# Lag work laid out by steps, x in two gap-free tiles, and new stage orders

## The diff under test

- `g`, `mod`, `mods` and `temporal` lie by step (step, sequence, chunk) instead of by sequence. A lag is then one cut of 32j columns: PE, DVE and POOL read and write one contiguous run. PE's transposes (`g_rows`, `mod_turned`) need the order by sequence; they read the new copies `g_seq` and `mod_seq`, and ScalarE makes one from the other (`g_by_seq`, a third operation in `mod_high`).
- `xs` held x with a zero ahead of each sequence, 65 columns each; it becomes `xs` and `x_prev` (x one step later), 64 columns each, with two more copies on ScalarE in each pass.
- The small addition of epsilon ahead of the first norm goes from DVE to ScalarE.
- The weights of the last products have a tile of their own (`late`), so that GpSimd does not restore them from their parts ahead of the drain; the drain's first half uses `vbank` instead of `xbank`.
- `add_carried` writes each half of the channels on its own for i < 2: ten operations instead of six.
- The order of the stages changes on PE, DVE, ScalarE and GpSimd, in the full pass, the first, the last and the fill.

```diff
-    grows:0-1 n1:0 n2:0-1 yT:0-1 w1:0 carry:0-1 soma:0-1
+    n1:0 grows:0-1 n2:0-1 yT:0-1 w1:0 soma:0 carry:0-1 soma:1
...
-        xs = sb("xs", [P, 2, EH, SEQ, 1 + T], F32R)
+        xs = sb("xs", [P, 2, EH, TOK], F32R)
+        x_prev = sb("x_prev", [P, 2, EH, SEQ, T], F32R)
...
-        g = [sb(f"g{i}", [P, EH, HSEQ, HT]) for i in range(2)]
-        mod = [sb(f"mod{i}", [P, HSEQ, HT]) for i in range(2)]
-        mods = [sb(f"mods{i}", [P, 2, HSEQ, HT], F32R) for i in range(2)]
-        temporal = [sb(f"temporal{i}", [P, EH, HSEQ, HT]) for i in range(2)]
+        g = [sb(f"g{i}", [P, EH, TOK]) for i in range(2)]
+        mod = [sb(f"mod{i}", [P, TOK]) for i in range(2)]
+        mods = [sb(f"mods{i}", [P, 2, TOK], F32R) for i in range(2)]
+        temporal = [sb(f"temporal{i}", [P, EH, TOK]) for i in range(2)]
+        g_seq = sb("g_seq", [P, EH, HSEQ, HT])
+        mod_seq = sb("mod_seq", [P, HSEQ, HT])
...
-        late_raw = gate[:].rearrange("c a (k e) -> c a k e", e=E)
-        wt_raw, wo_raw = late_raw[:, 0, :, :], late_raw[:, 1, :, :]
-        late_full = xT[:].rearrange("c a (k e) -> c a k e", e=E)
-        wt, wo = late_full[:, 0, :, :], late_full[:, 1, :, :]
+        late = sb("late", [P, 2, EH, E])
+        wt, wo = late[:, 0, :, :], late[:, 1, :, :]
...
+        def by_step(ap, h, n=HSEQ):
+
+            blocks = ap.rearrange("c (p b k) -> c b k p", b=n, k=NI)
+            blocks = blocks if n < HSEQ else blocks[:, h * n // 2:(h + 1) * n // 2, :, :]
+            return blocks if h == 0 else blocks[:, ::-1, :, :]
+
+        def by_seq(ap):
+
+            return ap.rearrange("c (p b k) -> c b p k", b=HSEQ, k=NI)
...
-            return xbank[e] if h == 0 else vbank[(DRAIN.phases[1] + e) % RING]
+            return vbank[(DRAIN.phases[1] + 2 * h + e) % RING][:, 0:HALF]
...
-                bank = v_bank(s, name, j)[:].rearrange("c (b t) -> c b t", b=HSEQ)
+                bank = v_bank(s, name, j)
                 m = mod[s.par]
-                last = split_matmul(bank[:, :, NI * j:HT], lambda a: lagw[:, a, j, e * P:(e + 1) * P],
-                                    lambda a: mods[s.par][:, a, :, 0:NI * (L - j)])
+                last = split_matmul(bank[:, STEP * j:], lambda a: lagw[:, a, j, e * P:(e + 1) * P],
+                                    lambda a: mods[s.par][:, a, 0:STEP * (L - j)])
                 if s is FIRST and e == 0 and 0 < j < L // 2:
                     pe.wait_ge(act_const, act_step(f"far{j}"))
                 if 0 < j < L // 2:
-                    last = pe.matmul(bank[:, :, 0:NI * j], lagw_far[:, L - j - LAGS, e * P:(e + 1) * P], m[:, :, 0:NI * j],
+                    last = pe.matmul(bank[:, 0:STEP * j], lagw_far[:, L - j - LAGS, e * P:(e + 1) * P], m[:, 0:STEP * j],
                                      start=True, stop=True)
                 last.then_inc(dve_filled, 1)
...
+                    if e == 0:
+                        pe.wait_ge(x_prev_ready, 2 * (s.n + 2))
                     for k in range(EH):
-                        last = split_matmul(bank[:], lambda a: wg[:, a, 0, k, col], lambda a: xs[:, a, k, :, 0:T], False,
+                        last = split_matmul(bank[:], lambda a: wg[:, a, 0, k, col], lambda a: x_prev[:, a, k, :, :].rearrange("c b t -> c (b t)"), False,
...
-                                            g[s.par][:, e, 4 * p:4 * p + 4, :], ident[:])
+                                            g_seq[:, e, 4 * p:4 * p + 4, :], ident[:])
...
-                pe.wait_ge(restored, 1)
-                pe.wait_ge(stats2_done, 16 * (DRAIN.n - 1))
                 for e in range(EH):
                     for k in range(EH):
-                        last = pe.matmul(drain_bank(h, e)[:, 0:HALF], wt[:, k, e * P:(e + 1) * P],
-                                         flat(temporal[1 - DRAIN.par][:, k, h * HSEQ // 2:(h + 1) * HSEQ // 2, :]),
+                        last = pe.matmul(drain_bank(h, e), wt[:, k, e * P:(e + 1) * P],
+                                         temporal[1 - DRAIN.par][:, k, :].rearrange("c (p x) -> c p x", p=L)[:, :, h * STEP // 2:(h + 1) * STEP // 2],
                                          start=(k == 0), stop=(k == EH - 1))
                     last.then_inc(held_filled, 1)
 
...
-                heavy(lag_banks, 0, 0, 1)
+                front(front_n1)
+                heavy(lag_banks, 0, 0, 4)
+                heavy(mod_turned)
+                heavy(lag_banks, 0, 4, 5)
+                tail(tail_temporal, 0)
+                heavy(lag_banks, 0, 5, 6)
+                tail(tail_temporal, 1)
                 heavy(g_rows, 0)
-                heavy(lag_banks, 0, 1, 6)
-                tail(tail_temporal, 0)
-                heavy(mod_turned)
-                tail(tail_temporal, 1)
+                heavy(lag_banks, 0, 6, 8)
                 heavy(g_rows, 1)
+                heavy(lag_banks, 0, 8, 9)
+                heavy(lag_banks, 1, 0, 1)
+                front(front_mod)
                 heavy(states, 0)
-                front(front_n1)
-                heavy(lag_banks, 0, 6, 9)
-                heavy(lag_banks, 1, 0, 3)
                 tail(tail_out, 0)
-                front(front_mod)
-                heavy(states, 1)
+                heavy(lag_banks, 1, 1, 2)
                 tail(tail_out, 1)
-                heavy(lag_banks, 1, 3, 5)
+                heavy(lag_banks, 1, 2, 5)
                 front(front_gate, 0, 0)
                 front(front_gate, 0, 1)
-                heavy(states, 2)
+                heavy(states, 1)
+                tail(tail_yT, 0)
                 front(front_gate, 1, 0)
-                tail(tail_yT, 0)
                 front(front_gate, 1, 1)
                 tail(tail_yT, 1)
+                heavy(states, 2)
+                tail(tail_w1)
                 heavy(lag_banks, 1, 5, 7)
-                tail(tail_w1)
+                tail(tail_w2)
+                front(front_soma, 0)
                 heavy(lag_banks, 1, 7, 9)
-                tail(tail_w2)
                 heavy(carried, 0)
                 heavy(carried, 1)
+                front(front_soma, 1)
                 heavy(carried_T, 0)
                 heavy(carried_T, 1)
-                front(front_soma, 0)
                 heavy(carried_T, 2)
-                front(front_soma, 1)
...
+                if s.heavy:
+                    act.wait_ge(dve_filled, s.dve("modT") + 1)
                 for h in range(2):
                     act.wait_ge(act_filled, s.act("n2", h) + 1)
-                    act.activation(by_chunk_step(half_of(flat(mod[1 - s.par][:]), h), h),
+                    act.activation(by_chunk_step(half_of(flat(mod_seq[:]), h), h),
                                    in_time(a_bank(s, "n2", h)[:, 0:HALF]), ACT.Sigmoid, bias=bn2c).then_inc(act_taken, 1)
 
             def mod_high(s):
 
                 act.wait_ge(act_taken, s.act("n2", 1) + 1)
-                act.activation(mod[1 - s.par][:], mod[1 - s.par][:], ACT.Copy, bias=0.5).then_inc(mod_ready, 1)
+                act.activation(mod_seq[:], mod_seq[:], ACT.Copy, bias=0.5).then_inc(mod_seq_ready, 1)
+                act.wait_ge(mod_seq_ready, s.n + 2)
+                act.activation(by_seq(mod[1 - s.par][:]), mod_seq[:].rearrange("c b (p k) -> c b p k", k=NI), ACT.Copy)\
+                    .then_inc(mod_ready, 1)
                 act.wait_ge(mod_ready, s.n + 2)
-                act.activation(mods[1 - s.par][:, 0, :, :], mod[1 - s.par][:], ACT.Copy).then_inc(mods_high, 1)
+                act.activation(mods[1 - s.par][:, 0, :], mod[1 - s.par][:], ACT.Copy).then_inc(mods_high, 1)
 
             def x_high(s):
 
                 act.wait_ge(xT_loaded, 16 * (s.n + 2))
-                act.activation(xs[:, 0, :, :, 1:], xT[:].rearrange("c k (b t) -> c k b t", b=SEQ), ACT.Copy).then_inc(xs_high, 1)
+                act.activation(xs[:, 0, :, :], xT[:], ACT.Copy).then_inc(xs_high, 1)
+                act.activation(x_prev[:, 0, :, :, 1:], xT[:].rearrange("c k (b t) -> c k b t", b=SEQ)[:, :, :, :T - 1], ACT.Copy)\
+                    .then_inc(x_prev_ready, 1)
+
+            def x_prev_low(s):
+
+                act.wait_ge(xs_low, s.n + 2)
+                act.activation(x_prev[:, 1, :, :, 1:], xs[:, 1, :, :].bitcast(F32).rearrange("c k (b t) -> c k b t", b=SEQ)[:, :, :, :T - 1],
+                               ACT.Copy).then_inc(x_prev_ready, 1)
+
+            def g_by_seq(s):
+
+                if s.heavy:
+                    act.wait_ge(act_filled, s.act("grows", 1) + 1)
+                act.wait_ge(g_ready, EH * (s.n + 2))
+                for e in range(EH):
+                    last = act.activation(g_seq[:, e, :, :].rearrange("c b (p k) -> c b p k", k=NI), by_seq(g[1 - s.par][:, e, :]),
+                                          ACT.Copy)
+                last.then_inc(g_seq_ready, 1)
 
             def squares_of(m, h):
+                if m == 0 and h == 0:
+                    act.wait_ge(table_ready, 1)
                 if m or h:
```

(126 more changed lines are left out.)

205 lines of the change are left out of this document (102 added, 103 removed).

## What the kernel has to compute

```python
ctx = causal_ema(x, tau_ctx)
wg = sigmoid(concat([x, ctx]) @ Wg.T + bg)
gated = x * wg
h1 = gelu(x @ Wn1.T + bn1)
mod = 0.5 + sigmoid(h1 @ Wn2.T + bn2)            # 128 traces d
traces[d] = causal_ema(gated * mod[..., d], tau_raws[d])
temporal = einsum('dbtc,dc->btc', traces, softmax(blend, axis=0))
gate = sigmoid(temporal @ Wtemp.T + btemp)
soma = gelu(x @ Wsoma.T + bsoma)
x = x + layernorm((soma * gate) @ Wout.T) * gamma + beta
# second layer: an adapter chosen by the language of each sequence
h = relu(x @ W1[lang] + b1[lang]);  a = x + h @ W2[lang] + b2[lang]
x = x + layernorm(a) * gamma[lang] + beta[lang]
```

## The kernel as it stood

| | |
|---|---|
| median of 3 runs | 706.27 us (703.76 to 706.48) |
| profiled execution | 706.01 us, span 704.2 us |
| PE busy | 675.6 us (96%) |
| PEld busy | 540.7 us (77%) |
| DVE busy | 635.7 us (90%) |
| ACT busy | 340.3 us (48%) |
| POOL busy | 559.3 us (79%) |
| chain that ended last | PE 88%, DVE 5%, POOL 4%, ACT 1% |

### Its profile

One profiled execution on the slowest core, in us unless ns is written; L12 is line 12 of the kernel. 1 busy time (PEld: TensorE's weight loads), 2 busy tenths in 40 slices (PEclk: granted clock), 3 DMA queues, 4 the chain that ended last, 5 costly groups with the idle time before them and its releaser, 6 DMA issues.

```text
span 704.2 us, 16835 instructions
## 1 busy us (share of the span) xinstructions
PE 675.6 (96%) x5382; PEld 540.7 (77%) x5382; DVE 635.7 (90%) x1554; ACT 340.3 (48%) x628; POOL 559.3 (79%) x635
## 2 busy tenths in 40 slices
PE   7899999999999999999999999999999999999863
PEld 4777888787787878878787887878788787877742
DVE  5888999998999999999999999999999999999865
ACT  7735355354535635453563645356363545634212
POOL 5686978969797896978799697878969787896934
PEclk9999999999999999999999999999999999999978
DMA  4303233251433315243241524334152423414351
GB/s 137 91 1 107 77 99 113 54 163 60 133 104 86 125 51 161 61 135 102 83 132 51 159 64 135 88 86 145 46 160 67 129 86 83 155 47 120 94 135 56
DMA packets 79390, 70.12 MB, mean 100 GB/s; under 512 B 40616, under 2 KB 66995, under 8 KB 79303
## 3 DMA queue, kind: packets, MB, share of 16 engines
q1 hardware_dynamic: 79158, 68.92, 33.3%
q10 hardware_dynamic: 144, 0.13, 0.1%
HBM read 60.60 MB, written 8.42 MB: 98 GB/s over the span
## 4 chain that ended last, share of the span: by engine, by line
PE 88%; DVE 5%; POOL 4%; ACT 1%; issue 1%; DMA 0%; DVEq 0%; POOLq 0%; ACTq 0%
PE xbank L509 24%; PE vbank L509 22%; PE vbank L542 7%; PE vbank L715 7%; PE abank L509 6%; PE abank L734 4%; POOL temporal L1257 3%; PE abank L667 3%; PE xbank L675 2%; PE abank L594 2%; PE abank L625 2%; PE abank L660 2%; PE abank L741 2%; PE vbank L749 2%; PE abank L608 1%
## 5 line engine op out<-in xcount | busy, mean ns | idle before, releaser
L1257 POOL TENSOR_TENSOR temporal<-temporal,prod 128x480 f32<-128x480 f32 (+14 forms) x480 | 376.8, 785 | 107.5 <-DVE prod L1415 72.3
L509 PE MATMUL vbank<-mods,lagw 128*128 128x512 f32 (+8 forms) x864 | 221.0, 373 | 0.0
L509 PEld LDWEIGHTS vbank<-mods,lagw 128*128 128x128 f32 x864 | 141.2, 190 | 14.3 <-DVE blended L1549 5.8
L1413 DVE TENSOR_TENSOR prod<-vbank,g 128x480 f32<-128x480 f32 (+7 forms) x256 | 135.7, 530 | 3.6 <-POOL temporal L1257 0.9
L1549 DVE TENSOR_TENSOR blended<-vbank,bw 128x512 f32<-128x512 f32 x192 | 119.7, 677 | 4.5 <-PE vbank L715 4.5
L509 PE MATMUL xbank<-xs,wg 128*128 128x512 f32 x360 | 96.1, 408 | 0.0
L542 PE MATMUL vbank<-mod,lagw_far 128*128 128x32 f32 (+6 forms) x448 | 91.2, 285 | 0.0
L542 PEld LDWEIGHTS vbank<-mod,lagw_far 128*128 128x128 f32 x448 | 81.6, 191 | 4.8
L509 PEld LDWEIGHTS xbank<-xs,wg 128*128 128x128 f32 x360 | 64.3, 188 | 17.9 <-issue 5.0
L1006 ACT ACTIVATE gate<-abank,betc 128x512 f32<-128x512 f32 x30 | 20.5, 688 | 113.1 <-PE abank L660 113.1
L1280 POOL TENSOR_TENSOR rows<-y,rows 128x1024 f32<-128x1024 f32 x30 | 71.7, 2390 | 0.0
(11 more groups left out here) (147 smaller groups left out, 1111.7 us busy)
## 6 DMA issues: line engine op xcount, KB each, us to landing
rows<-table_with_beta SPq DMA_DIRECT2D x128, 192.0 KB, 3.3
w<-in_w SPq DMA_DIRECT2D x256, 64.0 KB, 2.6
xT<-in_xT SPq DMA_DIRECT2D x16, 512.0 KB, 3.9
xn<-in_x SPq DMA_DIRECT2D x16, 512.0 KB, 3.9
out_dram<-y SPq DMA_DIRECT2D x15, 512.0 KB, 3.9
blended<-in_wgT SPq DMA_DIRECT2D x1, 512.0 KB, 4.7
out_dram<-y SPq DMA_DIRECT2D x2, 256.0 KB, 2.2
blended<-in_wsT SPq DMA_DIRECT2D x1, 256.0 KB, 3.9
```

Source lines behind the costliest of these rows:

```text
L509: last = pe.matmul(out, w(a), x(b), start=start and i == 0, stop=stop and i == 2)
L1257: pool.tensor_tensor(to, to, frm, ALU.add).then_inc(lags_added, 1)
L1413: last = dve.tensor_tensor(to[:, :, NI * j:HT], bank[:, :, NI * j:HT], g[s.par][:, e, :, 0:HT - NI * j], ALU.mult)
```

## Forecast, written ahead of the run

PE was taken to bound the middle of the kernel, busy in 44.00 of 44 us. From 706.3 us, minus 8 for segments, minus 2.5 at the end, plus 1 for start and new waits, came about 697 us, range 689 to 707.

## On the chip

New time over old: 1.0723, so slower.

The changed kernel takes 754.4 us (median of 4 runs, 752.67 to 763.83) against 705.88 us before (703.76 to 706.48). The ratio is 1.0723, with a 95% interval of 1.0691 to 1.0755: 7% slower, not 1% faster. The profiled execution has a span of 752.5 us against 704.2.

What follows compares the result with a forecast made beforehand.

Steps and rivals of the forecast that it cites:

- gets shorter only where PE's own work does, or at the two ends: Middle of the kernel: PE, busy in 44.00 of 44 us, bounds a pass of 40 us.
- I take back 1 us for the start and for new waits: Start of the kernel and new waits from the reordering: 1 us added to the forecast time.
- The segments' price: PE's lag matmuls: contiguous runs save 0.04 us for each of 14 cut lags, 0.6 us a pass, 8 us over 14 passes.
- The gaps in x: PE's matmuls on x: removing the gaps gives next to nothing, since they already lie on the fitted line.
- DVE loses 0.6 us a pass to ScalarE and gets as much back: DVE in each pass: 0.6 us of work goes to ScalarE, about the same returns in four more operations.
- The end: Ahead of the drain: DVE's second norm of half 1 moves behind the last additions to temporal, 2.5 us off the path.
- The start: Start of the kernel: with new waits, it shares the 1 us added to the forecast time.
- The strongest way to the other side: Lag matmuls: weight switching costs the time, PE gains nothing; ScalarE copies delay gates 0.4 us a pass: 711 us; slower 0.12.

## Review

### Why the prediction was wrong

The prediction was 697 us in a range of 689 to 707; the kernel took 754.4. The main cause is the place of `front_n1`. The change moved it to the head of the pass on PE, which works through its list in order, while the load of the x that it reads (xT) still stood behind eight w1 loads on SyncE, and these behind the end of w1 on PE. That closes a loop: n1 to the end of w1 31.3 us, 9.6 us of issues, 3.8 us until xT has landed and n1 starts, 44.7 us in all, against 41.0 us in which PE was busy. Eleven of 13 like passes took 44.1 to 44.7 us, where before each took 41.3 (the 40 us of the prediction were 1.3 too low); the two others took 46.1 and 45.9 at a granted clock of 0.96. With xT alone loaded ahead of w1 in the changed kernel the wait of PE at n1 was gone and the kernel took 730.83 us.

How the 42.9 us that the 13 like passes lost divide (the span of the same 13 passes in each trace):

| kernel | 13 passes, us | step |
|---|---|---|
| changed kernel | 579.7 | |
| xT issued ahead of the w1 loads | 557.9 | -21.8 |
| and the low part of x made later on GpSimd (and copied later on ScalarE) | 547.3 | -10.6 |
| new layout with all orders of the full pass as before (xT behind the w1 loads again) | 540.3 | -7.0 |
| kernel before | 536.8 | -3.5 |

Some 3.4 us of the first step are the two passes at the lower clock; with xT ahead of w1 the granted clock over the 13 passes was 1.00.

Point by point:

- **A pass "gets shorter only where PE's own work does, or at the two ends".** No run spoke against this, but it was read as if a pass could not get longer either. PE busy in 44 of 44 us means that nothing it waits for comes late in this order. It says nothing of how much later things may come, or how much earlier PE may ask. That is the step that failed: the prediction took the reordering as free but for 1 us in all ("I take back 1 us for the start and for new waits"), and with the orders of the full pass put back 39.4 of the 42.9 us were gone. What was needed was one look at the producer: in the trace of before, xT was issued at 306.70 us, some 0.5 us after the head of the pass at 306.16, landed at 311.3, and n1 came at 316.32. With n1 at the head, an xT that lands 5 us behind the head could not be there in time.
- **The segments' price.** The prediction took 0.6 us a pass from lag matmuls with contiguous runs. With that alone put into the kernel before, ten of the 13 passes took 41.06 to 41.08 us against 41.28 to 41.36, 0.2 us a pass, some 3 us over the kernel instead of 8. The kernel took 701.92 us (ratio 0.993 to 0.9962). The term was sized from one group: three matmuls of 288 columns took 0.54 us, the line through 256 and 512 columns gave 0.45, and all of the 0.09 was put down to the segments. Contiguous, in the same place of the order, they took 0.50. So less than half of the distance to the line was the segments; what the rest is was not tested, and the same contiguous group took 0.53 and 0.40 us in two places of the changed kernel's pass. A cost that is read as the rest above a fitted line belongs to all that differs between the groups: here also the small float32 matmul that follows each lag group with a far part, which the groups on the line do not have.
- **The gaps in x.** Taking them out gave next to nothing, as forecast: 12 gate matmuls take 2.98 us after and 3.00 before.
- **DVE loses 0.6 us a pass to ScalarE and gets as much back.** It got more. The same product that makes g went from 416 to 623 ns when only the layout was new (four of them a pass, +0.8 us), `add_carried` became ten operations, and DVE's busy time in a pass rose from 38.6 to 39.5 us. The changed orders put GpSimd's low part of x near DVE's second residual. With xT ahead of w1 the two ran side by side, 473 ns became 769, and DVE had 40.5 us a pass. So with xT ahead of w1 the pass was 42.9 us and the chain 48% DVE: behind the first limit lay a second, and only 21.8 us came back. With the low part of x made later the residual took 552 ns and another 10.6 us came back. The Trainium skill, page "SBUF — State Buffer", section "SBUF: two separate sides", says that a VectorE operation with two inputs in SBUF and a GpSimd operation that reads SBUF exclude each other for a whole instruction; the trace agrees, the residual that began at 364.70 us under such a GpSimd operation took 1.27 us and ended at 365.97, after the other's end at 365.68.
- **The end.** The second norm of half 1 did move behind the last additions to temporal, and from the last `carried_T` to the end of the span the drain took 30.7 us instead of 33.1, 2.3 us against a forecast of 2.5. That it fits is partly chance. PE waited 2.65 us ahead of the drain's first matmuls instead of 5.95, and these 16 then ran in 3.7 us instead of 6.2, at a granted clock of 1.00 instead of 0.56; the rest of the drain took 3.5 us longer, at 0.66 instead of 0.91. In the three other kernels with this drain it took 28.9, 29.0 and 29.6 us.
- **The start** cost 3.3 us instead of making part of the 1 us taken back. With the old orders of the full pass the first pass still ended at 60.3 us, so this lies in the start's own orders or in the layout. Its size is not firm: with only the lag matmuls made contiguous the first pass ended 2.7 us sooner than before, at a granted clock of 1.00 from 20 to 30 us instead of 0.83. It was not taken apart further.
- **The strongest way to the other side** was named as lag matmuls that gain nothing and copies on ScalarE that hold up its gates by 0.4 us a pass, 711 us. The copies cannot be the 48 us: with layout, tiles and copies in and the old orders in the full pass the kernel took 712.35 us, ratio 1.0067 to 1.012, and ScalarE was busy in 24.5 of 41.4 us. That is 0.3 us a pass more than before, about the size that was named. How much of it is ScalarE's copies and how much DVE's 0.9 us is not separated.

With n1 moved to the head and nothing else, the kernel before went to 803.83 us, ratio 1.1348 to 1.1428. This is more than the whole change cost, because there w1 ends 35.3 us behind the start of n1: 1.7 us more are two lag groups that stand ahead of w1, 0.8 us is a wait for DVE, and some 1.5 us is the granted clock, 0.62 and 0.65 in the 4.5 us behind the two waits that were read. The changed orders had shortened the loop that they opened.

What stays open: the last 7.0 us of the orders, between the kernel with xT early and the low part of x late and the one with all of the full pass's old orders, were not divided among PE, DVE and ScalarE. In these passes PE and DVE wait for each other in turn (PE on DVE's lag products 0.7 us at most, 14 times), and which place in the lists does it was not tried. Nor was the changed kernel run with `front_n1` alone back in its old place.

### What to carry to other kernels

When a stage moves earlier on an engine that works in order, look up when what it reads is issued and landed, and follow that back until it comes to the same engine: if it does, add up the loop and compare it with the engine's work in a pass. Here the rows of the trace of before give an estimate for n1 alone at the head of the pass: 32.7 us from the head to the end of w1 (306.16 to 338.85), 9.2 us from there to the issue of xT (297.5 to 306.70), 4.6 us until it lands, 46.5 us against a pass of 41.3. Run, it took 48.0 us or more: a new wait of 0.8 us for DVE and the lower granted clock behind waits of 4 us are not in that sum. An engine that is busy all the time shows that its inputs come in time for this order, not with what margin; and a queue that issues transfers is such an engine too, where a load behind eight others waits for what they wait for.

### What the runs showed that was not expected

- Eight w1 loads of 64 KB with a language looked up for each keep SyncE for 9.6 us, 1.2 us each, of which the instruction that issues the transfer is only 0.37 to 0.84 us.
- On DVE a product of 256 elements (one input in PSUM, one in SBUF) took 416 ns with its output in a half row of 32, and 615 to 630 ns with neighbours in time written 128 bytes apart; reads of the same kind from PSUM by the gated soma stayed at 420 ns. The Trainium skill, page "SBUF — State Buffer", section "Specifications (TRN2)", says that full bandwidth wants two or more hits on each 16-byte line of SBUF, and that each crossing to a new line costs a penalty. Before the change, neighbours in time lay 8 bytes apart, two to a line, and these numbers agree with that; no run here separates it from other costs of a wide stride.
- The granted clock of TensorE was 0.56 in the 6.2 us behind a wait of 5.95 us, so most of them at the lower of its two levels (1.2 GHz), and 1.00 (2.4 GHz) in the 3.7 us behind one of 2.65 us; the same 16 matmuls took 1.7 times as long at the lower one. In the changed kernel the waits at n1 were 2.4 to 3.2 us long, and behind two of the 13 the clock fell: 0.66 from 153 to 158 us, and the pass took 46.1 us.
